# A four-layer graph network: setup comparisons moved to VectorE, table products by part, graph layers' scale from row maxima, one layer norm spread over three engines

**Profile.** The page is one execution under the profiler, slowest core; times in us unless marked ns, Lnnn a source line. Parts: engine busy times, 40 slices in busy tenths (PEclk is TensorE's granted clock), DMA queues, the critical chain, the costliest instruction groups (busy, mean ns, idle before and its releaser), DMA issues.

```text
span 1748.5 us, 24965 instructions
## 1 busy us (share of the span) xinstructions
PE 1348.3 (77%) x6709; PEld 839.3 (48%) x6709; DVE 1284.9 (73%) x3825; ACT 755.1 (43%) x1388; POOL 819.6 (47%) x655
## 2 busy tenths in 40 slices
PE   3656666689898956799999999999722577778593
PEld 3333333345454556476776676777622322222352
DVE  8899999711423164588899889988578999996635
ACT  0488888244343520133333333333101488889110
POOL 5132232000000007888888888888553378888001
PEclk9989888798999975699999999999556589999696
DMA  1111111133332104444444444444312000000001
GB/s 37 39 46 46 47 44 42 57 108 116 108 105 70 63 14 103 98 114 121 122 116 118 122 122 115 119 122 121 98 56 82 0 1 1 1 0 1 3 1 28
DMA packets 103788, 119.06 MB, mean 68 GB/s; under 512 B 54124, under 2 KB 95909, under 8 KB 103710
## 3 DMA queue, kind: packets, MB, share of 16 engines
q1 hardware_dynamic: 70366, 87.98, 16.0%
q0 software_dynamic: 33344, 30.15, 8.1%
HBM read 66.11 MB, written 51.49 MB: 67 GB/s over the span
## 4 chain that ended last, share of the span: by engine, by line
DVE 43%; PE 20%; DMA 14%; issue 9%; POOL 6%; ACT 3%; SPq 2%; DVEq 1%; POOLq 0%; ACTq 0%
PE PS L1298 10%; DVE arena L667 8%; DMA arena<-src_part,counts_T 7%; DVE arena L666 6%; POOL arena L545 5%; DVE PS L1081 5%; DVE arena L1102 4%; DMA running_sums<-arena 4%; DVE arena L943 3%; DVE arena L919 2%; PE PS L1336 2%; DVE arena L929 2%; DMA dst_part_at_first_edge<-zeros 2%; PE PS L1287 1%; POOL dst_part_at_first_edge L528 1%
## 5 line engine op out<-in xcount | busy, mean ns | idle before, releaser
L545 POOL DMA_INDIRECT arena<-src_part,counts_T x345 | 439.4, 1274 | 105.2 <-issue 72.9
L574 POOL TENSOR_TENSOR arena<-arena 125x500 f32<-125x500 f32 (+1 forms) x175 | 196.1, 1152 | 92.0 <-ACT arena L1712 91.0
L1246 PE MATMUL PS<-arena 125*125 125x500 f16 x588 | 165.1, 440 | 90.7 <-DVE arena L667 79.5
L1298 PE MATMUL PS<-counts_T,arena 125*96 125x500 f16 (+1 forms) x1050 | 217.7, 364 | 7.7 <-DVE arena L764 7.7
L1525 PE MATMUL PS<-arena 125*97 125x500 f32 (+1 forms) x350 | 176.9, 607 | 41.8 <-DVE arena L1102 34.3
L667 DVE TENSOR_SCALAR arena<-arena 125x500 f16<-125x500 int16 x588 | 203.6, 346 | 0.0
L528 POOL DMA_INDIRECT dst_part_at_first_edge<-arena,row_of x25 | 31.9, 1277 | 343.9 <-DVE arena L864 336.5
L1298 PEld LDWEIGHTS PS<-counts_T,arena 125*96 125x96 f16 x1050 | 120.3, 126 | 108.6 <-issue 37.2
L1246 PEld LDWEIGHTS PS<-arena 125*125 125x125 bf16 x588 | 91.4, 158 | 164.8 <-issue 138.5
L1454 PE MATMUL PS<-arena,counts_T 125*96 125x500 f16 x380 | 152.3, 401 | 17.3 <-DVE arena L919 17.2
L1682 ACT ACTIVATE arena<-arena 125x480 f32<-125x480 f32 x85 | 51.3, 604 | 264.1 <-DVE arena L967 264.0
(11 more groups left out here) (336 smaller groups left out, 2590.6 us busy)
## 6 DMA issues: line engine op xcount, KB each, us to landing
dst_part_at_first_edge<-zeros SPq DMA_DIRECT2D x120, 166.0 KB
arena<-dst_part_at_first_edge SPq DMA_DIRECT2D x85, 234.4 KB
running_sums<-arena SPq DMA_DIRECT2D x85, 234.4 KB
arena<-src_part,counts_T POOLq DMA_INDIRECT x345
counts_T<-src_last_steps SPq DMA_DIRECT2D x21, 244.1 KB
lent_counts<-counts_T SPq DMA_DIRECT2D x6, 762.9 KB
counts_T<-lent_counts SPq DMA_DIRECT2D x6, 762.9 KB
X<-x SPq DMA_DIRECT2D x2, 1171.9 KB
```

Of the source, the lines that this page charges most:

```text
L545: pool.indirect_dma_start(out=Z[:, slot, k, :], out_offset=None, in_=P_dram, in_offset=bass.IndirectOffsetOnAxis(ap=src_idx[:, i * G + k:i ...
L574: pool.tensor_tensor(v, v, dst_rows[:, k % 2, 0, 0:nn], ALU.add).then_inc(att_added, 1)
L1246: pe.matmul(PS[0:P, bass.ds(regs[j], B * W)], onehotL[:, hot(s), :], onehotR[hot(s)], start=False, stop=True, skip_group_check=True).then_ ...
L1298: last = pe.matmul(PS[0:D, 512 * (k % 2):512 * (k % 2) + nn], SPL[:, s, b, :] if isinstance(b, int) else SPL[:, s, bass.ds(b, 1), :].rearr ...
```

**Timings so far.**

- time, median of 3 (lowest, highest): 1748.44 us (1747.42, 1752.87)
- the profiled execution: time, span: 1750.35 us, 1748.5 us
- mean granted TensorE clock: 0.874
- busy: TensorE products, VectorE, ScalarE, GpSimd: 77%, 73%, 43%, 47%
- chain that ended last: VectorE, TensorE, DMA, issue, GpSimd: 43%, 20%, 14%, 9%, 6%
- L498 and L499, GpSimd's comparisons, 125x3125: 8.2 and 8.3 us
- L605, VectorE, an operation of 1x425 just before L606: 0.59 us
- L593 on 85x625: beside the comparisons, and later: 1.76 and 0.49 us
- L1298, L1454, L1455: largest products of the layers: 217.7, 152.3, 148.5 us

**Reference program.**

```python
h = relu(layernorm(x)); x = x + L0(h)   # 3 graph convolutions
h = relu(layernorm(x)); x = x + L1(h)   # messages per edge, batch norms, sum by target
h = relu(layernorm(x)); x = x + L2(h)   # attention over the edges
h = relu(layernorm(x)); x = x + L3(h)   # mean of the neighbours, batch norm

def L0(h):
    h = relu(h @ W_in.T + b_in)
    for l in range(3):                  # norm = dinv[row] * dinv[col], dinv = rsqrt(degree)
        h = h + relu(segment_sum(norm * (h @ W[l].T)[row], col) + b[l])
    return h @ W_out.T + b_out
```

**Modification.**

- Setup: GpSimd's two comparisons of all nodes go to VectorE, ahead of its work on the edges. The selection of each of five parts is signalled by itself, and TensorE multiplies part by part (one of eight products stays behind a later wait). The products that clear six PSUM banks move ahead of the wait for ScalarE's counts.
- Graph layers: the largest scaled value is found from the largest value of each row times the row's `dinv`; of seven ranges the last two are scaled after the maximum has gone to TensorE. Two small operations are merged or moved behind the split. ScalarE does the first ReLU.
- Layer norm ahead of the edge layer: VectorE still sums rows; GpSimd subtracts the mean, ScalarE squares, and VectorE sums the squares of a group one group later.

```diff
             pool.memset(onehotR[0], 0.0).then_inc(hots_zero, 1)
-            pool.wait_ge(ld_edges, 48)
-            pool.tensor_scalar(below[:, 0, 0:N], iota_n[:, 0:N], run_last, None, ALU.is_ge).then_inc(runs_below, 1)
-            pool.tensor_scalar(below[:, 1, 0:N], iota_n[:, 0:N], run_last, None, ALU.is_gt).then_inc(runs_below, 1)
...
+            for g in range(NG):
+                bl = slice(G * g, G * g + G)
+                pool.wait_ge(means_known, g + 1)
+                pool.tensor_tensor(H[:, bl, :], X[:, bl, :], lnm[:, bl].unsqueeze(2).to_broadcast([P, G, D]), ALU.add).then_inc(means_off, 1)
...
             dve.wait_ge(ld_edges, 48)
+            dve.tensor_scalar(below[:, 0, 0:N], iota_n[:, 0:N], run_last, None, ALU.is_ge).then_inc(runs_below, 1)
+            dve.tensor_scalar(below[:, 1, 0:N], iota_n[:, 0:N], run_last, None, ALU.is_gt).then_inc(runs_below, 1)
...
-                ins = dve.scalar_tensor_tensor(sel[:, c, :], iota_s[0:RR, :], cols[:, 1, c:c + 1], sel_a, ALU.is_lt, ALU.mult)
-                if c == RC - 1:
-                    ins.then_inc(tile_tables, 1)
-                else:
-                    link(ins)
+                dve.scalar_tensor_tensor(sel[:, c, :], iota_s[0:RR, :], cols[:, 1, c:c + 1], sel_a, ALU.is_lt, ALU.mult
+                                         ).then_inc(tile_tables, 1)
+                dve.wait_ge(tile_tables, c + 1)
...
+            def peaks(k):
+                bl, nb = blocks_of(k)
+                link(dve.tensor_reduce(row_top[:, bl], H[:, bl, :], AX.X, ALU.max))
             def scaled(k):
                 bl, nb = blocks_of(k)
                 link(dve.tensor_tensor(TMP[k], H[:, bl, :], over_blocks(dinv[:, bl], nb), ALU.mult))
-                link(dve.tensor_reduce(maxima[:, k:k + 1], TMP[k].rearrange("p b c -> p (b c)"), AX.X, ALU.max))
+            LATE = len(PB) - 2
             def find_scale():
-                link(dve.tensor_reduce(top, maxima, AX.X, ALU.max))
-                dve.tensor_scalar(top_spread, ones[:, :], top, None, ALU.mult).then_inc(top_ready, 1)
+                link(dve.tensor_tensor(row_top, row_top, dinv[:, :], ALU.mult))
+                link(dve.tensor_reduce(top, row_top, AX.X, ALU.max))
+                dve.tensor_scalar(top_spread, ones[:, :], top, 1.0e-30, ALU.mult, ALU.max).then_inc(top_ready, 1)
+                for k in range(LATE, len(PB)):
+                    scaled(k)
                 dve.wait_ge(prod_psum, n_prod[0] + 1)
...
-            def to_h(bl, ps, g):
-                dve.tensor_scalar(H[:, bl, :], ps, 0.0, None, ALU.max).then_inc(prod_used, 1)
-            products(to_h)
+            n_prod[0] += NG
+            for k in range(len(PB)):
+                dve.wait_ge(prod_used, -(-blocks_of(k)[0].stop // G))
+                peaks(k)
+                if k < LATE:
+                    scaled(k)
...
                     if l < 2:
-                        scaled(k)
+                        peaks(k)
+                        if k < LATE:
+                            scaled(k)
...
                 dve.wait_ge(prod_used, n_prod[0] + 1)
-                deviations(bl, G)
+                link(dve.tensor_reduce(lnm[:, bl], X[:, bl, :], AX.X, ALU.add))
+                dve.tensor_scalar(lnm[:, bl], lnm[:, bl], -1.0 / D, None, ALU.mult).then_inc(means_known, 1)
+                if g:
+                    deviations_summed(g - 1)
+            def deviations_summed(g):
+                bl = slice(G * g, G * g + G)
+                dve.wait_ge(off_squares, g + 1)
+                link(dve.tensor_reduce(lnv[:, bl], Y[:, bl, :], AX.X, ALU.add))
             products(to_x)
+            deviations_summed(NG - 1)
...
-            pe.wait_ge(tile_tables, 1)
             HALF = S // 2
-            for h in range(2):
-                for q in range(4):
-                    if h == 1 and q == 3:
-                        pe.wait_ge(run_rows_known, 1)
-                    for c in range(RC):
-                        last = pe.matmul(PS[0:P, (4 * h + q) * 512:(4 * h + q) * 512 + HALF], tq[:, q, c, :],
-                                         sel[:, c, h * HALF:(h + 1) * HALF], start=(c == 0), stop=(c == RC - 1))
+            for c in range(RC):
+                pe.wait_ge(tile_tables, c + 1)
+                for n in range(7):
+                    pe.matmul(PS[0:P, n * 512:n * 512 + HALF], tq[:, n % 4, c, :],
+                              sel[:, c, n // 4 * HALF:(n // 4 + 1) * HALF], start=(c == 0), stop=(c == RC - 1))
+            pe.wait_ge(run_rows_known, 1)
+            for c in range(RC):
+                last = pe.matmul(PS[0:P, 7 * 512:7 * 512 + HALF], tq[:, 3, c, :], sel[:, c, HALF:2 * HALF], start=(c == 0), stop=(c == RC - 1))
             last.then_inc(step_tables, 1)
             pe.wait_ge(step_tables_used, 1)
+            pe.wait_ge(hots_zero, 1)
+            for k in range(BANKS):
+                last = pe.matmul(slots[k], onehotR[0][:, 0:P], onehotR[0], start=True, stop=True)
+            last.then_inc(slot_free, BANKS)
             pe.wait_ge(upto_cols, 2)
...
+            for g in range(NG):
+                act.wait_ge(prod_psum, n_prod[0] + 1)
+                act.activation(H[:, G * g:G * g + G, :], PO[n_prod[0] % 2][0:P, :, 0:D], ACT.Relu).then_inc(prod_used, 1)
+                n_prod[0] += 1
...
+            for g in range(NG):
+                act.wait_ge(means_off, g + 1)
+                act.activation(Y[:, G * g:G * g + G, :], H[:, G * g:G * g + G, :], ACT.Square).then_inc(off_squares, 1)
```

More of the change, by code:

```diff
@@ L219, in build_program @@
         top_spread = take(P, P)
-        maxima = take(P, len(PB))
+        row_top = take(P, B)
         top, half_scale, unscale = take(P, 1), take(P, 1), take(P, 1)
@@ L267, in build_program @@
         sums_here = [sem(f"sums_here{g}") for g in range(NG)]
+        means_known, means_off, off_squares = sem("means_known"), sem("means_off"), sem("off_squares")
         block_sums, node_sum, msg_scale, shifted, x_dev, x_dev_sq = (
@@ L747, in find_scale @@
                 dve.wait_ge(prod_used, n_prod[0])
-                link(dve.tensor_scalar(top, top, 1.0e-30, None, ALU.max))
                 link(dve.tensor_scalar(top.bitcast(i32), top.bitcast(i32), EXPONENT, None, ALU.bitwise_and))
@@ L751, in find_scale @@
                 link(dve.reciprocal(half_scale, unscale))
-                link(dve.tensor_scalar(dinv_unscaled, dinv[:, :], unscale, None, ALU.mult))
             n_split = [0]
@@ L777, in _ @@
             rsqrt(dinv[:, :])
-            def to_h(bl, ps, g):
-                dve.tensor_scalar(H[:, bl, :], ps, 0.0, None, ALU.max).then_inc(prod_used, 1)
-            products(to_h)
+            n_prod[0] += NG
[4 more added lines that the diff above has]
+                    scaled(k)
             dve.wait_ge(ld_p, 16 * 4)
-            for k in range(len(PB)):
-                scaled(k)
             for l in range(3):
@@ L787, in _ @@
                 split(half_scale, True)
+                link(dve.tensor_scalar(dinv_unscaled, dinv[:, :], unscale, None, ALU.mult))
                 if l == 1:
@@ L1228, in _ @@
             last.then_inc(step_counts, 1)
[L1229 to L1232, removed]
             pe.wait_ge(win_tables, 2)
@@ L1646, in _ @@
             transposes()
-            n_prod[0] += NG
+            for g in range(NG):
+                act.wait_ge(prod_psum, n_prod[0] + 1)
+                act.activation(H[:, G * g:G * g + G, :], PO[n_prod[0] % 2][0:P, :, 0:D], ACT.Relu).then_inc(prod_used, 1)
+                n_prod[0] += 1
             for l in range(3):
```

**After the run.** New time over old: 0.9862, so faster.

The changed kernel took 1727.04 us (median of four, 1726.18 to 1729.39), beside 1750.65 us for the kernel before in the same comparison: a ratio of 0.9862, 95% interval 0.9838 to 0.9887: faster, clear of the noise, though by less than 2%. 23.6 us went where 25 were forecast, and the time lies inside the range. The terms behind the sum are another matter.

A forecast was written before the change was run, and what follows sets the result against it. One engine at a time was taken to bound the kernel where the change acts, the others waiting. Setup 18.3, later layers 1.6, first layer 1, layer norm 5: 26 us, taken as 25, giving 1723.5 us, range 1715 to 1732.

The forecast's parts named there:

- the setup: Chain on VectorE that starts everything: 18.3 us would go, and what it gains would move the whole rest forward.
- moving GpSimd's comparisons away: Setup: frees about 12 us at two additions and 1.3 us in the next conversion; net of comparisons on VectorE, about 10.4 us.
- the additions had been held by GpSimd's comparisons: Setup: two one-lane additions, 6.70 and 6.62 us, last as long as GpSimd's comparisons beside them, so were taken as held up.
- the table products by part: Setup: of 10.07 us behind the last selection, most slips under the loop building selections; 3.5 us stay, 6.5 us go.
- the clearing products' move: Setup: of the clearing products' 2.71 us about 1.4 us go, since VectorE's own slot table then ends last.
- The step that failed: Setup's chain on VectorE: what it gains was claimed to move the whole rest forward; the setup's gain was 18.3 us.
- The graph layers: Gains of 0.8 us in each of layers two and three, plus 1 us counted for the first layer.
- The first layer: Graph layers: would start 3.5 us earlier but later waits for edge attributes; 1 us counted.
- the wait for edge attributes: First graph layer: attributes come behind the zero stores, last piece 7.45 us of transfer, leaving 1 us of 3.5 us.
- the two later layers: Layers two and three: last reduction and scaling trade places with a wait for TensorE, two small operations go; 0.8 us each.
- The layer norm: VectorE's five passes per group become three, GpSimd and ScalarE taking the others: 18.3 us become about 13.2, 5 us go.
- The rival to the forecast: Graph and edge layers' three largest product groups: clock 10% lower returns 52 us, time about 1775 us; chance of slower 0.03.

**Why the time was right and its terms were not.**

**The main cause of the gain.** The kernel became 23.6 us faster because the setup reaches the one-hots 20.5 us sooner; half of that was lost again in the one-hot stage, and the stages behind it gave about as much as had been lost, and a little more. The setup starts the one-hots 20.5 us sooner, where 18.3 were forecast, and its parts came near their sizes. First, moving GpSimd's comparisons away freed the two additions on VectorE (6.70 and 6.62 us to 0.60 and 0.59) and put 1.9 us of comparisons there. That gave 12.3 us instead of 10.4: I took 1.5 us for each comparison and it is 0.95, and I left out a copy between the additions, which fell from 1.06 to 0.38 us. That the additions had been held by GpSimd's comparisons was an inference from long durations side by side (6.70 and 6.62 us beside 8.2 and 8.3); it is borne out by their fall to the time of the like operation just before them, 0.60 us. The Trainium skill, GPSIMD Engine Reference, Specifications, names such a contention, of GpSimd with VectorE instructions that have two SBUF inputs; these additions have two, and the trace agrees. Second, the table products by part gave 6.7 us (6.5 forecast). Third, the clearing products' move gave 1.6 us at the start of the one-hots (1.4 forecast). The parts are read from the two traces; only the third was also run by itself.

**The step that failed.** The forecast took a sooner start of the one-hots as moving the whole rest forward. Half of it was lost in the one-hot stage itself, which ended only 10.0 us sooner. GpSimd's first gather of edge runs was issued in 19.08 us instead of 1.44; ScalarE stood 15.6 us for its rows, and with it the windows, TensorE and VectorE, which stood for 10.2 us in four stops, the longest 7.5 us. I had read the clearing products only as 2.71 us on the way, not as the reason for VectorE's 1.49 us standing, in which that gather was issued.

This is shown, not argued. With only the clearing products put back behind the counts, the changed kernel took 1715.2 us (0.9812 of before, where the change has 0.9862). With only that move made in the kernel before, it took 1759.3 us, 0.65% slower, and the gather took 19.12 us. With the move kept and a break of 0.64 us put before the one-hots, the gather took 1.43 us and the kernel 1713.4 us, 0.9803 of before. So the move, forecast at 1.4 us of gain, costs this kernel about 9 us, (0.9862 - 0.9812) of 1748 us, and the want of a break alone about 10, (0.9862 - 0.9803) of 1748; both sizes are good to a few microseconds, as the intervals of the ratios are.

**What made up for it.** The graph layers gave 6.1 us where 2.6 were forecast. The first layer starts 5.4 us sooner within its stage, not 3.5, since ScalarE's first ReLU and VectorE's maxima now run beside the products: 10 of these (1.34 us) stand in the chain ahead of the first maximum, where 50 (5.71 us) stood before. And I let the wait for edge attributes swallow most of it, as if the transfers were bound to an earlier event. They are not: that load is queued after TensorE's own statistic products, and the stretch from those to the attributes' landing took 60.9 us before and 60.6 after. By the last wait ahead of the second layer 0.7 us of the gain was lost, since the 32 products behind the attributes' landing took 9.60 us instead of 8.31, at a mean granted clock of 0.71 instead of 0.83. From their last waits on, the two later layers start 1.1 and 0.8 us sooner (0.8 each forecast); 1.2 us were lost between the two and 0.7 us gained behind the start of the third, neither of which was followed up. The layer norm gave 5.9 us (5 forecast): VectorE's five passes of 0.66 us became three, with GpSimd's 0.99 us and ScalarE's 0.60 us covered but for 1.6 us. Another 1.2 us came later, which was not followed up either.

So 18.3 + 2.6 + 5 = 25.9 us was forecast and taken as 25, and 20.5 - 10.5 + 6.1 + 5.9 + 1.2 = 23.2 us was measured between the traces. The total was right by luck: a loss of 10.5 us that I had not seen stood against terms that I had cut too far or sized a little low.

**The rival to the forecast**, a granted clock 10% lower in the three largest product groups, did not come: they took 218.7, 151.5 and 147.7 us after, 518 in all as before, and the mean clock is 0.870 after and 0.874 before. One stretch, the products behind the attributes' landing, did run slower, by 1.3 us.

**What stays open.** Why a break matters. In the four kernels in which the one-hots followed VectorE's earlier work without a break, the gather that met their start was held for 17.8 to 24.0 us, until VectorE stopped. Every gather that met one-hots begun after VectorE had stood passed in 1.2 to 1.6 us, even though they then ran on for far longer. Its place behind the start hardly tells the two apart: the held ones began 0.39 to 0.75 us behind the first one-hot, and with the clearing products put back the second gather, 0.58 us behind it, passed in 1.21 us; but that one followed the first gather by 0.30 us, so it is not quite the same case. The Trainium skill, SBUF — State Buffer, Who interferes with whom, says that a transfer which VectorE seems to stall is one whose descriptors GpSimd writes, short of time on the port pair that it shares with VectorE. Of GpSimd and a VectorE instruction that uses both of its ports, whoever issues first gets the shared pair for the whole instruction, says the same section of the Trainium skill. The held gathers agree with it in that none was done before VectorE stopped; but they were held across more than eighty short instructions (0.24 and 0.33 us each), not across one, and no run here shows which ports these use. The 49 other gathers of the changed kernel, most of them issued amid the same instructions, show that an instruction's form alone does not tell which gather is held. How short a break may be was not tried below 0.64 us. Of the 14.0 us between the spans of the changed kernel and the one with a break, 9.3 lie ahead of the end of the one-hots; the others were not traced.

**What to carry to other kernels.**

Before a wait is taken out, list what other engines do while it lasts: here 1.5 us of standing on VectorE let through a gather from GpSimd that the next stage needed. A shift of a whole stage is worth its end, not its start, so compare the stage's own waits after the shift (the longest duration of one instruction, here 19.08 us beside a median of 1.40, finds such a case at once). Where a transfer's wait seems to swallow a gain, ask what queues the transfer: if it is the stage that moves, the wait moves with it.

**What the runs showed of the hardware that was not expected.**

- In each of four kernels one issue of an indirect transfer on GpSimd took 17.8 to 24.0 us against a usual 1.2 to 1.6, and ended 0.4 to 1.3 us after VectorE's last instruction, never before.
- With a stand of 0.64 us on VectorE ahead of a run of short instructions, every later gather of that run passed, at 1.2 to 1.6 us each. Whether GpSimd had just worked or had rested did not decide: without such a stand a gather 0.60 us behind its work was held, with one a gather after 15.5 us of rest passed.
- VectorE's additions of two operands on one lane were stretched elevenfold (0.60 to 6.70 us) beside a GpSimd comparison, while a memset between them kept its 0.42 us and a copy took 1.06 us instead of 0.38.
